# Value sums of a whole sequence in eight tiles over two PSUM banks, with the banks and the order of reads rearranged

**Trace summary.** One profiled execution on the slowest core, in us unless ns is written; L12 is line 12 of the kernel. 1 busy time (PEld: TensorE's weight loads), 2 busy tenths in 40 slices (PEclk: granted clock), 3 DMA queues, 4 the chain that ended last, 5 costly groups with the idle time before them and its releaser, 6 DMA issues.

```text
span 162.3 us, 5500 instructions
## 1 busy us (share of the span) xinstructions
PE 140.3 (86%) x2065; PEld 117.5 (72%) x2071; DVE 119.6 (74%) x343; ACT 98.7 (61%) x386; POOL 66.2 (41%) x116
## 2 busy tenths in 40 slices
PE   7998998999999999999899995796279999999600
PEld 7857786989888888788787874553036999999500
DVE  4996689578969789798998974454723788999630
ACT  3244976868969698898989881013104876777200
POOL 8999050001108043070601001565400188888880
PEclk9999999999999999999999996559978999999985
DMA  4854222274114501139863000891022231000000
GB/s 110 193 88 83 49 42 58 70 219 133 30 35 123 159 4 27 35 114 375 324 263 125 6 2 4 212 361 42 16 66 65 58 80 34 27 21 22 30 0 0
DMA packets 20435, 15.04 MB, mean 93 GB/s; under 512 B 9055, under 2 KB 17768, under 8 KB 20411
## 3 DMA queue, kind: packets, MB, share of 16 engines
q1 hardware_dynamic: 19403, 13.32, 28.1%
q0 software_dynamic: 864, 1.19, 2.5%
q10 hardware_dynamic: 144, 0.20, 0.7%
HBM read 7.24 MB, written 6.24 MB: 83 GB/s over the span
## 4 chain that ended last, share of the span: by engine, by line
PE 54%; POOL 15%; DVE 14%; issue 8%; ACT 7%; POOLq 0%; DVEq 0%
PE ps L577 16%; POOL out L501 9%; PE ps L555 8%; PE ps L583 6%; POOL rstd L506 5%; DVE pt L956 4%; ACT prob_x L824 4%; PE ps L524 4%; PE ps L643 3%; DVE qx L929 2%; PE ps L550 2%; PE ps L592 2%; PE ps L609 2%; PE ps L606 2%; PE ps L598 2%
## 5 line engine op out<-in xcount | busy, mean ns | idle before, releaser
L577 PE MATMUL ps<-pt,vx 128*64 128x128 f32 (+2 forms) x448 | 35.2, 297 | 4.0 <-DVE pt L956 3.6
L577 PEld LDWEIGHTS ps<-pt,vx 128*64 128x64 f32 x448 | 29.8, 211 | 9.0 <-DVE pt L956 5.2
L824 ACT ACTIVATE prob<-ps,mx 128x64 f32<-128x64 f32 (+1 forms) x128 | 29.7, 376 | 2.8 <-DVE mx L945 2.8
L453 POOL TENSOR_TENSOR rstd<-var_eps,neg_half 128x2 f32<-128x2 f32 x8 | 5.7, 707 | 58.8 <-DVE var_eps L979 58.8
L824 ACT ACTIVATE prob_x<-ps,mx 128x77 f32<-128x77 f32 x128 | 29.5, 393 | 0.0
L787 ACT ACTIVATE av_all<-ps 128x256 f32<-128x256 f32 (+1 forms) x31 | 10.2, 333 | 27.1 <-PE ps L577 14.6
L901 ACT ACTIVATE pt<-ps,b_cur 128x128 f32<-128x128 f32 x60 | 17.2, 371 | 4.1 <-PE ps L751 4.1
L501 POOL DMA_INDIRECT out<-qx x15 | 16.1, 1071 | 3.0 <-issue 3.0
L751 PE MATMUL ps<-av_all,w_cur 128*128 128x128 f32 x120 | 16.4, 280 | 0.4 <-ACT av_all L787 0.4
L956 DVE STREAM_TRANSPOSE pt<-prob_x 128x768 f32<-128x768 f32 x16 | 15.6, 972 | 0.5 <-ACT prob_x L824 0.2
L764 PE MATMUL ps<-w_all,pt 128*128 x120 | 15.7, 275 | 0.0
(11 more groups left out here) (158 smaller groups left out, 245.8 us busy)
## 6 DMA issues: line engine op xcount, KB each, us to landing
slots<-pad SPq DMA_DIRECT2D x8, 520.0 KB, 4.5
w_all<-in_L_ffn_w SPq DMA_DIRECT2D x4, 512.0 KB, 4.1
vx<-in_L_ffn_w SPq DMA_DIRECT2D x1, 2048.0 KB, 9.9
vx<-v_sb SPq DMA_DIRECT2D x44, 32.0 KB, 1.9
qx<-slots SPq DMA_DIRECT2D x15, 65.0 KB, 1.8
x<-in_x SPq DMA_DIRECT2D x2, 256.0 KB, 4.4
b_all<-in_L_ffn_b SPq DMA_DIRECT2D x1, 512.0 KB, 4.9
slots<-pad SPq DMA_DIRECT2D x1, 455.0 KB, 3.3
```

The lines of the kernel that those rows point to most:

```text
L577: last = mm(o, vx[:, b, i, :, :, 2 * u + h].rearrange("p j w -> p (j w)"), blocks_of[:, h, first:first + step * (number - 1) + 1:step, :], ...
L824: last = nc.scalar.activation(o, bank(pair(m) + i)[:, at:at + size], ACT.Exp, bias=mx[:, m % 2, i, a:a + 1])
```

**Old kernel.**

| | before |
|---|---|
| median of 3 executions | 165.44 us (163.72 to 165.92) |
| profiled execution, its own time | 164.17 us |
| span of the profile | 162.3 us |
| TensorE matmul busy | 140.3 us, 86% |
| TensorE weight load busy | 117.5 us, 72% |
| VectorE busy | 119.6 us, 74% |
| ScalarE busy | 98.7 us, 61% |
| GpSimd busy | 66.2 us, 41% |
| value matmuls (line 577) | 448 instructions, 35.2 us busy, 16% of the chain |
| read of sums by ScalarE (line 787, from `ps` to `av_all` and others of that shape) | 31, 10.2 us busy, 27.1 us idle before |

**Task.**

```python
# windowed self-attention: keys within 32 positions
scores = jnp.einsum('bhqd,bhkd->bhqk', q, k) / d ** 0.5
scores = jnp.where(band[None, None], scores, -jnp.inf)   # |i - j| <= 32
out = jnp.einsum('bhqk,bhkd->bhqd', softmax(scores), v)
x = layernorm(x + out @ w_out + b_out)
# cross-attention on 77 context rows, all keys
x = layernorm(x + cross(x, ctx) @ Wo.T + bo)
# top-1 mixture of 8 experts, gelu, hidden width 512
x = layernorm(x + p[top1] * (gelu(x @ w1[e] + b1[e]) @ w2[e] + b2[e]))
```

**Change tried.** A sequence's value sums are made in one go, in each odd step, in tiles of 64 partitions by 32 columns: two groups of partitions r, each with a bank of its own (`AV` and `AV + 1`, the latter being the bank of constants, formerly `OUT`), and four groups of columns g. Constant products (384 columns of bf16) stand ahead of the wait for the turned probabilities, three for each of the first two sequences and two for each later one. Output projections move to the upper half of the bank `BACK`, so that `back` waits for the layer norm before it, and the residual's product moves behind the wait for the features. Cross values get a buffer of their own, `v_x`, filled by GpSimd, and their projection and read come in step 3 of the pipeline, formerly 4 and 5. ScalarE reads the sums behind its feature copies. The counts that the DMA issues wait for are translated to whole sequences.

```diff
-        BACK, FEAT, AV, OUT = 4, 5, 6, 7
+        BACK, FEAT, AV, CONST = 4, 5, 6, 7
+        OUT_AT = 256
...
+            g.memset(v_x[:, :, :, HD + 1:, :], 0.0).then_inc(s_v_x, 1)
+            g.memset(v_x[:, :, :, HD:HD + 1, :], 1.0).then_inc(s_v_x, 1)
...
+            def filler(b, n, at=0):
+                for _ in range(n):
+                    mm(bank(b)[:, at:], ones_bf[:], wide[:, at:], start=True, stop=True)
...
-            def values(m):
-                c, n = chains[m // UNITS], m % UNITS
-                b, u = divmod(n, 2)
-                pe.wait_ge(s_pt, m + 1)
+            def values(q, constants):
+                c, b = chains[q // B], q % B
+                if q >= 1:
+                    pe.wait_ge(s_av, q)
+
+                filler(CONST, constants, S)
+                pe.wait_ge(s_pt, 2 * q + 2)
...
                 for k, (i, (first, step, number, query)) in enumerate(zip(c.key_blocks, c.sums)):
-                    for h in range(2):
-                        o = bank(AV)[64 * h:64 * h + 64, u * S + query:u * S + query + number * Q]
-                        last = mm(o, vx[:, b, i, :, :, 2 * u + h].rearrange("p j w -> p (j w)"), blocks_of[:, h, first:first + step * (number - 1) + 1:step, :],
-                                  start=k == 0, stop=k == len(c.sums) - 1, tile_position=(0, 64 * h), skip_group_check=True)
+                    for g in range(G):
+                        for r in range(2):
+                            keys_of = slice(2 * Q * r, 2 * Q * r + 2 * Q)
+                            last = mm(bank(AV + r)[Q * g:Q * g + Q, query:query + number * Q],
+                                      vx[keys_of, b, i, 2 * r:2 * r + 2, :, g].rearrange("p j w -> p (j w)"),
+                                      blocks_of[g // 2][keys_of, g % 2, first:first + step * (number - 1) + 1:step, :],
+                                      start=k == 0, stop=k == len(c.sums) - 1, tile_position=(2 * Q * r, Q * g), skip_group_check=True)
                 last.then_inc(s_av_ps, 1)
...
             def back(n):
                 if n == 0:
-                    pe.wait_ge(cross.s_kn, 2)
+                    pe.wait_ge(cross.s_v_sb, 1)
+                else:
+                    pe.wait_ge(s_normed, n)
...
-                mm(bank(OUT)[:, 0:CH * D], ident[:], x_bo[:, of_pair(k), :].rearrange("p b d -> p (b d)"), start=True, stop=False)
                 pe.wait_ge(s_att_t, n + 1)
+                mm(bank(BACK)[:, OUT_AT:OUT_AT + CH * D], ident[:], x_bo[:, of_pair(k), :].rearrange("p b d -> p (b d)"), start=True, stop=False)
...
-                if m == 4:
+                if m == 3:
                     pe.wait_ge(cross.s_kn, 2)
-                    project_values(cross, 0, OUT)
+                    project_values(cross, 0, BACK)
                     project_values(cross, 1, FEAT)
+                if n >= 1 and part == 0:
+                    normed_features(n - 1)
                 if n >= 0 and n < PAIRS and part == 0:
                     back(n)
-                if n >= 1 and part == 0:
-                    normed_features(n - 1)
...
-                if m < 4:
-                    filler(OUT, 1)
-                if m < 2 * UNITS:
-                    values(m)
+                if m < 2:
+                    filler(CONST, 1, S)
+                if m < 2 * UNITS and m % 2 == 1:
+                    values(m // 2, 3 if m < 4 else 2)
...
             def read_values(b):
-                act.wait_ge(s_av_ps, 2 * b + 2)
-                copy(av_all[:, b % B].rearrange("p u s -> p (u s)"), bank(AV)[:, 0:2 * S]).then_inc(s_av, 1)
+                act.wait_ge(s_av_ps, b + 1)
+                copy(av_all[:, b % B], ps[:, AV:AV + 2, 0:S]).then_inc(s_av, 1)
...
-                if m == 5:
-                    values(cross, 0, OUT)
+                if m == 3:
+                    values(cross, 0, BACK)
                     values(cross, 1, FEAT)
+                if n >= 0 and n < PAIRS and part == 2:
+                    att_features(n)
+                if n >= 1 and n <= NCH and part == 2:
+                    next_queries(n - 1)
                 if m >= 2 and m % 2 == 0 and m <= 2 * UNITS:
                     read_values(m // 2 - 1)
-                if n >= 0 and n < PAIRS and part == 2:
-                    att_features(n)
                 if n >= 1 and part == 1:
                     normed_features(n - 1)
-                if n >= 1 and n <= NCH and part == 2:
-                    next_queries(n - 1)
...
                 if m >= 4:
-                    dve.wait_ge(s_av_ps, m - 3)
+                    dve.wait_ge(s_av_ps, (m - 4) // 2 + 1)
```

More of the change, by code:

```diff
@@ L133, in build @@
         v_sb = sb("v_sb", [S, B, J, W, G])
+        v_x = sb("v_x", [SK, B, J, W, G])
+        s_v_x = sem("s_v_x")
         vx = sb("vx", [P, B, NQ, J, W, G])
@@ L177, in build @@
         self_.kn, cross.kn = kn, kn_x
+        self_.v_sb, cross.v_sb = v_sb, v_x
         self_.kv_t, cross.kv_t = xt, context_t
@@ L257, in build @@
         normed = qx_flat[:, NB * RW:NB * (RW + D)].rearrange("p (j r) -> p j r", j=NB)
-        xin_t = av_all[:].rearrange("p b u s -> p (b u s)")[:, 0:NB * P].rearrange("p (j r) -> p j r", j=NB)
+        xin_t = av_all[:].rearrange("p b r s -> p (b r s)")[:, 0:NB * P].rearrange("p (j r) -> p j r", j=NB)
         hid = pt[:].rearrange("p n k -> p (n k)")[:, 0:2 * FC * P].rearrange("p (a c n) -> p a c n", a=2, c=FC)
@@ L317, in spread_head @@
                 queue.dma_start(vx[Q * j:Q * j + n, halves(half), i, j, :, :],
-                                v_sb[Q * i:Q * i + n, halves(half), j, :, :]).then_inc(s, 16)
+                                c.v_sb[Q * i:Q * i + n, halves(half), j, :, :]).then_inc(s, 16)
         halves = lambda half: slice(ROWS * half, ROWS * half + ROWS)
@@ L353, in spread_values @@
                 if not c.masked:
-                    sp.wait_ge(s_av_ps, (half + 1) * B)
+                    sp.wait_ge(s_av_ps, (half + 1) * ROWS)
                 for j in heads:
@@ L365, in load_w2 @@
                 sp.dma_start(w2_all[:, first:first + 2], t["L0_ffn_w2"][first:first + 2].rearrange("e (c p) d -> p e c d", p=P)).then_inc(s_w2_all, 16)
-            load_w2(0, 4)
-            load_w2(2, 6)
+            load_w2(0, 2)
+            load_w2(2, 3)
             spread_values(cross, 0, range(J))
-            load_w2(4, 11)
-            load_w2(6, 13)
+            load_w2(4, 5)
+            load_w2(6, 6)
             spread_values(cross, 1, range(J))
@@ L378, in _ @@
                 end = min(first + PACK, SLOTS // P)
-                sp.wait_ge(s_av_ps, UNITS + 2 + first // PACK)
+                sp.wait_ge(s_av_ps, B + 1 + first // PACK // 2)
                 sp.dma_start(parts[:, first * RW:end * RW], pads[:, 0:(end - first) * RW]).then_inc(s_prefilled, 16)
-            sp.wait_ge(s_av_ps, 2 * UNITS)
+            sp.wait_ge(s_av_ps, 2 * B)
             sp.dma_start(w1_all, t["L0_ffn_w1"].rearrange("e d f -> d e f")).then_inc(s_w1_all, 16)
@@ L528, in value_bias @@
             def value_bias(c):
-                mm(bank(OUT)[:, c.at * D:c.at * D + D], bias_cols[:, 4 + c.at:5 + c.at].broadcast_to([P, P]), c.w[3],
+                mm(bank(CONST)[:, c.at * D:c.at * D + D], bias_cols[:, 4 + c.at:5 + c.at].broadcast_to([P, P]), c.w[3],
                    start=True, stop=True).then_inc(s_bias_ps, 1)
@@ L558, in scores @@
                 last.then_inc(s_scores, 1)
-            def values(m):
-                c, n = chains[m // UNITS], m % UNITS
-                b, u = divmod(n, 2)
-                pe.wait_ge(s_pt, m + 1)
-                if n == 0:
+            def filler(b, n, at=0):
[7 more added lines that the diff above has]
+                pe.wait_ge(s_pt, 2 * q + 2)
+                if b == 0:
@@ L565, in values @@
                     pe.wait_ge(c.s_vx[0], 16 * (J - 1 if c.masked else J) * len(c.loads_v))
-                if m == 0:
+                if q == 0:
                     pe.wait_ge(s_vx_last, 16 * len(c.loads_v))
-                if n == 2 * ROWS:
+                if b == ROWS:
                     pe.wait_ge(c.s_vx[1], 16 * J * len(c.loads_v))
-                if u == 0 and m >= 2:
-                    pe.wait_ge(s_av, m // 2)
                 size = 10 if c.masked else 3 * NQ
-                blocks_of = pt[:, n % 4, 0:2 * size * Q].rearrange("p (g k y) -> p g k y", g=2, y=Q)
+                blocks_of = [pt[:, (2 * b + u) % 4, 0:2 * size * Q].rearrange("p (g k y) -> p g k y", g=2, y=Q) for u in range(2)]
@@ L579, in values @@
                 last.then_inc(s_av_ps, 1)
-            def filler(b, n):
-                for _ in range(n):
-                    mm(bank(b), ones_bf[:], wide[:], start=True, stop=True)
             def back(n):
                 if n == 0:
-                    pe.wait_ge(cross.s_kn, 2)
+                    pe.wait_ge(cross.s_v_sb, 1)
+                else:
+                    pe.wait_ge(s_normed, n)
                 for i in range(CH):
```

(32 more changed lines are left out.)

**Effect.** The edit cost 2.5% of the run time.

The kernel got slower: 168.9 us against 164.46 us, ratio 1.0248, 95% interval 1.0196 to 1.0300. The profiled execution took 167.48 us with a span of 165.6 us (before: 164.17 and 162.3). Executions in a slower state of the chip are left out of every ratio here, which leaves a single one for the experiment with the sums in halves and for the last, so that neither has a ratio, and the trace of the last is of a slower execution.

A forecast was written before the change was run, and what follows sets the result against it. TensorE was taken to bound the self stage, with VectorE and ScalarE nearly full in the cross stage. Gains of 3.0, 1.4 and 0.8 us against costs of 0.4, 0.5 and 0.8 took 3.5 off 165.4: 162.0 us, range 159.7 to 164.9.

The forecast's parts named there:

- the loop: Self and cross stages: cheaper value sums save 3.0 us over three self periods and 1.4 us over three and a half cross.
- the opening: Start of the pipeline: the first values leave the way of the third scores, a gain of about 0.8 us.
- GpSimd's new fills: Opening: the fills come ahead of GpSimd's 1.21 us of queries, a cost of about 0.4 us.
- ScalarE's earlier read of the cross values: Opening: ScalarE reads the cross values just behind their matmuls, a cost of 0.5 us.
- the last pair: End of attention: residual product (0.63 us) behind the attention features and a double block of values cost 0.8 us.
- The size of the sums: TensorE's values per sequence: an estimated 1.1 us instead of 2.2 (self), 0.85 instead of 1.85 (cross).
- Two constant products: TensorE, each sequence: two products of 384 columns cost at most 0.5 us back.
- the floor: Loop: VectorE's work limits the self stage's gain to 1.0 us per period; in the cross stage 0.4 us is counted.
- The rival that I named: Value sums: small tiles don't run side by side, say 40 ns an instruction; about 169 us; slower by over 2%: 0.08.

The follow-up runs named there:

- the last: Changed kernel with projection back, fills late and twelve constant products in the idle stretch, now without two ahead of each later sequence's values: 162.27 to 175.54 us, no ratio.

**Why the prediction was wrong.**

**What was forecast.** 162.0 us, 3.5 us off: 4.4 us gained in the loop and 0.8 in the opening, against 0.4 for GpSimd's new fills, 0.5 for ScalarE's earlier read of the cross values, and 0.8 in the last pair. Measured was a ratio of 1.0248 (168.9 us against 164.46), in the profiles 3.3 us more. Two steps failed: the opening, forecast at a net 0.1 us of loss, lost 2.85 us, and the loop, forecast at 4.4 us of gain, lost 0.6 us. The first made the kernel slower; the second is the larger miss. Times are given below by when the scores of a step start, of the 32 steps (half a sequence each) of the attention pipeline.

**The main cause of the slowdown: the opening, where TensorE runs dry and then has half its clock.** By the scores of step 7 the changed kernel lags 2.85 us of the final 3.3. Three parts of the change act there:

- GpSimd's fills of the new value buffer hold up VectorE. I had priced them by GpSimd's own later work, at 0.4 us. But VectorE's operation on `rel` (the relative positions for the band), on which everything after it hangs, took 2.16 us instead of 1.22 and ended 0.19 us after GpSimd's last fill (10.46 and 10.27 us). With the fills behind the queries it took 1.23 us, the first scores came at 13.61 instead of 14.52 us, and the ratio went from 1.0248 to 1.0162. The Trainium skill, page "SBUF — State Buffer", section "SBUF: two separate sides", says that VectorE in some of its modes and GpSimd take turns at one pair of ports, each for a whole instruction; that VectorE ends just behind the fill here, as it ended 0.18 us behind GpSimd's previous fill in the kernel before, agrees.
- The projection of the cross values, one step earlier, makes TensorE wait 1.81 us for cross keys that VectorE hasn't made yet, and ScalarE wait 3.89 us for the projection, where it would make exponentials. I had put 0.5 us on it. Put back alone, it took the ratio from 1.0248 to 1.0142, with intervals that overlap. With the fills behind the queries as well ("both moves" from here on) the ratio was 1.0111 (1.0049 to 1.0173), clear of the changed kernel's 1.0196 to 1.0300.
- The sums of a whole sequence wait for both halves' turned probabilities. Behind the opening that wait is short (0.58 us at most in the changed kernel's self stage); in the opening, where VectorE is late with the first queries, it leaves TensorE idle for 1.95 us as soon as the projection is out of the way. With both moves and the sums of each half in its own step TensorE waited 0.78 us there, and step 7 came at 33.43 instead of 34.93 us (33.20 before the change). The forecast had only a gain of 0.8 us there.

What makes such waits dear is what comes behind them. The granted clock fell to the lower of its two levels, 1.2 of 2.4 GHz, and with both moves made the cross projection took 3.69 us instead of 1.97 and a step's scores 1.28 instead of 0.73. It is shown by the pair of kernels with both moves that differ by nine constant products in the idle stretch: the sums start at the same time (27.88 and 27.89 us), the clock stays full in one, and the scores of step 7 start at 32.18 instead of 34.93 us. That is one trace of each. The stretches at half clock lasted 3.4 us in the changed kernel, 6.8 us with both moves and 10.2 us with the projection alone put back, so the 2.75 us are the price in that trace and not a fixed one; for the whole kernel with the stretch filled the ratio, 1.0061 (0.9894 to 1.0228), does not decide. The Trainium skill, page "TensorE: Matmul & The Clock Gate", section "What's actually happening", says that the lower level is the default and that activity releases the upper one. The traces agree in part: the clock fell around idle stretches and stayed full where one was filled, but with the projection put back it stayed at half from 17.1 to 27.3 us, while TensorE was busy throughout.

**The size of the sums was about right, and the term built on it was not.** A sequence's sums were forecast at 1.1 us (self) and 0.85 us (cross), and took 0.94 and 0.93 us. Two constant products, put at 0.5 us at most (0.59 by the row that was given for it), took 0.49 us. So TensorE's work fell by about 0.8 us a sequence in the self stage and 0.4 us in the cross stage. The forecast took 1.0 us per four steps of the self stage and 0.4 us per four of the cross stage from it. But the sixteen steps from 12 to 28 took 39.33 us instead of 39.45, and all steps from 7 to 31 took 59.86 us instead of 59.26, of which 0.50 us is one halt of TensorE in step 8's scores. The failed step is the floor: I compared busy times of VectorE and ScalarE with the period and took the difference as room. They stand in a cycle with TensorE. In the self stage four steps did fall, from 10.39 to 9.91 us (43.15 to 53.54 before, 46.69 to 56.60 after), and there the chain goes from the odd step's turned probabilities through the sums of the whole sequence (1.03 us), ScalarE's exponentials and the next scores, with the constant products (0.33 us) on it in one of two sequences. My reading is that the 1.0 us that left the even steps was not on that cycle. In the cross stage, where 14.4 of 35.7 us of the chain had been on ScalarE and VectorE already, four steps took 9.75 us (scores of steps 21 and 25 at 71.74 and 81.49 us) against 9.69 before (68.95 and 78.64), so nothing came back.

With both moves and the sums of each half in their own step, in four tiles, the same sixteen steps took 38.08 us, against 39.01 for whole sequences in an otherwise equal kernel, although a sequence then costs TensorE 1.46 us instead of 0.94. That supports the cycle, by one trace. It is not the only thing that could hold the loop: the output projection with the residual's product, moved behind the wait for the features (0.63 and 0.46 us), and VectorE's statistics behind it (0.51 us) stand on the new chain too, and no run put the banks or the order of these pieces back.

**The last pair was overpriced.** I had forecast 0.8 us for the residual product behind the features and the double block of sums. From the scores of step 31 to the end of the span it took 69.7 us, and 69.8 before; the expert blocks lie in there too, so this shows only that nothing was lost in all.

**The rival that I named did not happen.** Small tiles that don't run side by side would have been slower; they ran at 14.7 ns an instruction (0.94 us for 64). That its time, about 169 us, is near the measured 168.9 is chance. The time came by another way, which the forecast did not hold among its terms: waits in the opening and the clock behind them.

**What to carry to other kernels.**

Work taken off the busiest engine shortens a pipelined loop only where it stands on the cycle of waits; put the sums behind the last wait apart from those that could have been made during it, and count only the first. An opening or any stretch where the other engines are the bound needs TensorE's small pieces spread over it: merging two of them behind the later wait, or moving one ahead of its operand, can leave it idle, and the clock that is lost behind the gap can cost more than the gap (2.75 us behind 1.95 here). Price a new fill on GpSimd by what VectorE does at that moment, not by GpSimd's own queue.

**What the runs showed of the hardware that I had not expected.**

- Short idle stretches of TensorE stood ahead of half clock in the attention stages: 1.63 and 1.81 us in the changed kernel (3.4 us at half clock behind each), 1.77 us with the projection back (10.2 us), 1.76 us with the fills late (3.4 us), 1.95 us with both moves (6.8 us), 1.52 and 2.16 us with the sums in halves (3.4 us each). Behind 1.26 us at the start with both moves, and behind 0.83 and 0.48 us with the stretch filled, it stayed full. In the kernel without the later constant products it fell in the cross stage too, with no idle stretch above 0.86 us there.
- Eight tiles of 64 by 32 ran 64 float32 instructions in 0.94 us (14.7 ns each). Four tiles at a time ran 32 in 0.73 us (22.8 ns each), so making the same tiles in two groups cost 0.52 us a sequence.
- TensorE stood still for 2.16 us in the midst of one step's scores, with no wait in the profile, in the kernel that makes the sums in halves. The changed kernel shows such a gap of 0.50 us at 39.1 us in its chain. What held it stays open.
